# Rotating the keys from PSUM to PSUM, and stacking the queries by engine copies

**Profile.** One profiled execution on the slowest core, in us unless ns is written; L12 is line 12 of the kernel. 1 busy time (PEld: TensorE's weight loads), 2 busy tenths in 40 slices (PEclk: granted clock), 3 DMA queues, 4 the chain that ended last, 5 costly groups with the idle time before them and its releaser, 6 DMA issues. The chain is left out here.

```text
span 342.7 us, 5359 instructions; the slowest of 8 cores (337.3 to 342.7 us)
## 1 busy us (share of the span) xinstructions
PE 285.7 (83%) x1988; PEld 216.7 (63%) x1988; DVE 240.8 (70%) x327; ACT 147.5 (43%) x247; POOL 129.2 (38%) x115
## 2 busy tenths in 40 slices
PE   0799999696389988897994997999989758999980
PEld 0377778575256666565773566666767347899970
DVE  0695789999999999995352599689899633551115
ACT  1875662266611131453243354456566043533320
POOL 2387476667610377884000043040311011442223
PEclk9999999989699999998597598799999896999996
DMA  6936431334340012295999399798600000000001
GB/s 87 304 131 142 165 123 64 123 122 147 127 154 2 0 64 92 92 233 228 202 203 214 91 262 263 208 254 202 139 3 3 0 0 0 2 0 2 0 3 61
DMA packets 19002, 38.65 MB, mean 113 GB/s; under 512 B 2336, under 2 KB 4384, under 8 KB 18848
## 3 DMA queue, kind: packets, MB, share of 16 engines
q1 hardware_dynamic: 18976, 38.31, 41.3%
HBM read 27.81 MB, written 8.91 MB: 107 GB/s over the span
## 5 line engine op out<-in xcount | busy, mean ns | idle before, releaser
L938 ACT ACTIVATE at_probs<-ps 128x1024 f32<-128x1024 f32 (+7 forms) x64 | 38.6, 624 | 30.5 <-PE ps L846 29.7
L962 DVE TENSOR_TENSOR at_acc<-at_probs,at_acc 128x960 f32<-128x960 f32 (+14 forms) x60 | 48.5, 809 | 4.2 <-ACT at_probs L938 0.4
L433 PE MATMUL ps<-q_diag,pj_k_hi 128*128 128x256 f32 (+8 forms) x100 | 31.5, 383 | 15.7 <-ACT q_diag L551 8.4
L673 DVE TENSOR_TENSOR pj_run_max<-ps,pj_run_max 128x960 f32<-128x960 f32 (+14 forms) x60 | 39.6, 683 | 6.9 <-PE ps L438 6.3
L433 PEld LDWEIGHTS ps<-q_diag,pj_k_hi 128*128 128x128 f32 x100 | 19.7, 207 | 23.1 <-ACT q_diag L551 8.8
L807 POOL TENSOR_TENSOR at_w_abs<-at_w_abs,at_w_scale 128x512 f32<-128x512 f32 x4 | 5.7, 1418 | 74.7 <-DVE at_w_abs L970 74.7
L318 POOL TENSOR_TENSOR pj_rotated<-pj_proj,pj_rope_t 128x512 f32<-128x512 f32 x16 | 22.9, 1432 | 26.7 <-ACT pj_proj L522 25.7
L395 PE MATMUL ps<-wv_hi,xt_hi 128*128 128x512 f32 x64 | 30.7, 480 | 2.0 <-DVE wv_lo L627 2.0
L395 PE MATMUL ps<-xt_hi,wk_hi 128*128 128x512 f32 x64 | 29.1, 454 | 3.9 <-ACT pj_proj L522 3.9
L1233 DVE SCALAR_TENSOR_TENSOR v_all<-ps,s_gu,v_all 128x256 f32<-128x256 f32 x16 | 7.7, 483 | 31.7 <-PE ps L1136 30.1
L661 DVE TENSOR_TENSOR pj_rotated<-pj_rotated,pj_turned 128x512 f32<-128x512 f32 (+1 forms) x20 | 27.8, 1390 | 2.7 <-POOL pj_turned L324 2.3
(11 more groups left out here) (163 smaller groups left out, 704.4 us busy)
## 6 DMA issues: line engine op xcount, KB each, us to landing
parts<-pj_k_hi SPq DMA_DIRECT2D x16, 256.0 KB, 2.0
parts<-pj_k_lo SPq DMA_DIRECT2D x16, 256.0 KB, 2.1
xt_hi<-parts SPq DMA_DIRECT2D x15, 256.0 KB, 5.8
xt_lo<-parts SPq DMA_DIRECT2D x15, 256.0 KB, 6.5
v_all<-w_t SPq DMA_DIRECT2D x12, 256.0 KB, 7.9
x_raw<-x_t SPq DMA_DIRECT2D x6, 512.0 KB, 4.9
w_i<-w_ffn SPq DMA_DIRECT2D x4, 768.0 KB, 7.7
wk_hi<-parts SPq DMA_DIRECT2D x9, 256.0 KB, 4.7
```

The costliest lines, as they stand in the source:

```text
L433: nc.tensor.matmul(to, keys, q_diag[:, g, n * heads:(n + 1) * heads, TQ - made:], start=True, stop=False)
L673: nc.vector.tensor_tensor(there, here, there, ALU.max).then_inc(max_taken, 1)
L938: nc.scalar.activation(to, here[:, :, :, seen(e)], ACT.Exp, scale=SCALE).then_inc(exp_done, 1)
L962: nc.vector.tensor_tensor(a, p, a, ALU.add).then_inc(added, 1)
```

**Old kernel.**

| what | value |
| --- | --- |
| time, median of 3 runs | 342.81 us (342.8 to 343.22) |
| the profiled execution's own time | 344.49 us |
| span of its slowest core | 342.7 us |
| TensorE busy | 285.7 us (83%) |
| VectorE busy | 240.8 us (70%) |
| ScalarE busy | 147.5 us (43%) |
| GpSimd busy | 129.2 us (38%) |

**Reference program.**

```python
def _apply_rope(x, cos, sin):
    x1, x2 = (x[..., :d // 2], x[..., d // 2:])
    return concatenate([x1 * cos - x2 * sin, x1 * sin + x2 * cos], axis=-1)

q = split_heads(_bitlinear(x, w_q)); k = split_heads(_bitlinear(x, w_k)); v = split_heads(_bitlinear(x, w_v))
q = _apply_rope(q, cos, sin);        k = _apply_rope(k, cos, sin)
scores = einsum('bhqd,bhkd->bhqk', q, k) * scale          # then the causal mask
y = einsum('bhqk,bhkd->bhqd', softmax(scores), v)
x = layernorm(x + _bitlinear(y, w_o)); x = layernorm(x + ffn(x))
```

**Modification.** VectorE shuffles the halves of a tile from the product's bank into a fixed bank (TURN_BANK), makes the cosine product from the first and the sine product from the second; ACT's copy is gone, POOL adds, and products rotate over three banks. The maxima start beside the first tile of v2. The twelve DMAs that stacked the queries become copies by ACT, DVE and POOL. Key block 1 is loaded right after key block 0.

```diff
-SINE_BY_POOL = [u for u, (kind, b, g) in enumerate(ROTATED) if kind == "k" and (b == 2 and g % 2 or b == NB - 1)]
+RING = 3
+TURN_BANK = RING
-BESIDE.update({("v", 2, 1): 5, ("v", 2, 2): 5, ("v", 2, 3): 6})
+BESIDE.update({("v", 2, i): 4 for i in range(4)})
...
+        def bank_of(r):
+            return r if r < TB else (r - TB) % RING
...
+        def stacked(r, h):
+            part = q_lo if r == 2 else q_hi
+            return q_diag[r * HD:(r + 1) * HD, :, h, :], part[h * HD:(h + 1) * HD, :, :].bitcast(F32)
...
                 load_keys(sp, 0, parts, k_slots, k_loaded)
+                load_keys(sp, BLOCKS.index(1), parts, k_slots, k_loaded)
                 store_keys(3)
...
-                for r, part in enumerate((q_hi, q_hi, q_lo)):
-                    for h in range(HG):
-                        sp.dma_start(q_diag[r * HD:(r + 1) * HD, :, h, :].bitcast(F32),
-                                     part[h * HD:(h + 1) * HD, :, :].bitcast(F32)).then_inc(q_loaded, 16)
...
+                def add_parts(u):
+                    w, _ = tokens(u)
+                    pool.wait_ge(cos_done, u + 1)
+                    pool.wait_ge(sin_done, u + 1)
+                    nc.gpsimd.tensor_tensor(rotated[:, u % 2, 0:w], rotated[:, u % 2, 0:w], turned[:, u % 2, 0:w],
+                                            ALU.add).then_inc(rope_done, 1)
...
-                    at_least(pe, prod_copied, NUMBER[product] - 3)
+                    at_least(pe, values_copied, reused - turned_before)
+                    at_least(pe, cos_done, turned_before)
...
-                    nc.scalar.activation(proj[:, u % 2, 0:w], ps[:, r % 4, 0:w], ACT.Copy).then_inc(prod_copied, 1)
...
-                    if product in (("k", 1, 2), ("k", 1, 3)):
-                        place_queries(range(2 * i - 4, 2 * i - 2))
+                    if product in (("k", 1, 1), ("k", 1, 2)):
+                        place_queries(range(2 * i - 2, 2 * i))
...
+                def swap_and_cosine(u):
+                    r = NUMBER[ROTATED[u]]
+                    w, table = tokens(u)
...
+                    dve.wait_ge(prod_ready, r + 1)
+                    at_least(dve, sin_done, u)
+                    nc.vector.stream_shuffle(ps[:, TURN_BANK, 0:w], ps[:, bank_of(r), 0:w], swap).then_inc(swapped, 1)
...
+                    at_least(dve, split_hi, u - 1)
+                    at_least(dve, split_lo, u - 1)
+                    nc.vector.tensor_tensor(rotated[:, u % 2, 0:w], ps[:, bank_of(r), 0:w], table[:, 0, :],
+                                            ALU.mult).then_inc(cos_done, 1)
+
+                def by_sine(u):
+                    w, table = tokens(u)
+                    dve.wait_ge(swapped, u + 1)
+                    at_least(dve, rope_done, u - 1)
+                    nc.vector.tensor_tensor(turned[:, u % 2, 0:w], ps[:, TURN_BANK, 0:w], table[:, 1, :],
+                                            ALU.mult).then_inc(sin_done, 1)
...
                 for g in range(G):
                     negate_maxima(g)
+                    if g:
+                        nc.vector.tensor_copy(*stacked(*STACK_BY_DVE[g - 1])).then_inc(stacked_by_dve, 1)
...
+STACK_BY_ACT, STACK_BY_DVE, STACK_BY_POOL = [(0, 1), (0, 2), (0, 3), (1, 0)], [(1, 2), (1, 3), (2, 3)], [(2, 0), (2, 1), (2, 2)]
```

More of the change, by code:

```diff
@@ L91, with slot_of @@
 EARLY = 4
+FIRST_SLOTS = {0: 0, BLOCKS.index(1): 1, BLOCKS.index(3): 2, BLOCKS.index(2): 3}
+assert sorted(FIRST_SLOTS) == sorted(FIRST_SLOTS.values()) == list(range(NB)) and BLOCKS[0] == 0
+def slot_of(s):
+    return FIRST_SLOTS.get(s, s % NS)
 def load_keys(sp, s, parts, k_slots, k_loaded):
@@ L97, in load_keys @@
     for r, part in enumerate((0, 1, 0)):
-        sp.dma_start(k_slots[s % NS][r * HD:(r + 1) * HD].bitcast(F32),
-                     parts[part, g, b].rearrange("(j d) t -> d j t", d=HD)).then_inc(k_loaded[s % NS], 16)
+        sp.dma_start(k_slots[slot_of(s)][r * HD:(r + 1) * HD].bitcast(F32),
+                     parts[part, g, b].rearrange("(j d) t -> d j t", d=HD)).then_inc(k_loaded[slot_of(s)], 16)
 def project_program(nc, x_t, xq_t, w_t, rope, rope_q, hidden, parts, v_all, q_hi, q_lo, tail_rows, mask, ident16,
-                    ident, ones, mean_of, wv_hi, wv_lo, wk_hi, wk_lo, xt_hi, xt_lo, q_diag, x_raw, ps, k_slots, k_loaded, q_loaded, wo_loaded):
+                    ident, ones, mean_of, wv_hi, wv_lo, wk_hi, wk_lo, xt_hi, xt_lo, q_diag, x_raw, ps, k_slots, k_loaded, stacks, wo_loaded):
     with ExitStack() as ctx:
@@ L120, in project_program @@
         rope_own = sb("rope_own", [P, 2, TQ], F32)
-        proj = sb("proj", [P, 2, BLK], F32)
         turned = sb("turned", [P, 2, BLK], F32)
@@ L150, in project_program @@
         x_hi_done, x_lo_by_dve, x_lo_by_pool = sem("x_hi_done"), sem("x_lo_by_dve"), sem("x_lo_by_pool")
-        prod_ready, prod_copied = sem("prod_ready"), sem("prod_copied")
-        turn_done, cos_done, rope_done = sem("turn_done"), sem("cos_done"), sem("rope_done")
-        sin_by_dve, sin_by_pool = sem("sin_by_dve"), sem("sin_by_pool")
+        prod_ready, values_copied = sem("prod_ready"), sem("values_copied")
+        swapped, cos_done, sin_done, rope_done = sem("swapped"), sem("cos_done"), sem("sin_done"), sem("rope_done")
         split_hi, split_lo, diag_done = sem("split_hi"), sem("split_lo"), sem("diag_done")
@@ L157, in project_program @@
         neg_done, max_back, max_placed = sem("neg_done"), sem("max_back"), sem("max_placed")
+        stacked_by_act, stacked_by_dve, stacked_by_pool = stacks
         spans = maxima_beside()
@@ L220, in load_rope @@
                     else:
-                        sp.wait_ge(rope_done, TURN["k", b - 2, G - 1] + 1)
+                        sp.wait_ge(cos_done, TURN["k", b - 2, G - 1] + 1)
+                        sp.wait_ge(sin_done, TURN["k", b - 2, G - 1] + 1)
                     sp.dma_start(rope_t[:, b % 2], rope[b]).then_inc(rope_loaded[b % 2], 16)
@@ L275, in _ @@
                     sp.wait_ge(lo_stored[g], 16 * NB)
[L276 to L281, removed]
-                for r, part in enumerate((q_hi, q_hi, q_lo)):
-                    for h in range(HG):
-                        sp.dma_start(q_diag[r * HD:(r + 1) * HD, :, h, :].bitcast(F32),
-                                     part[h * HD:(h + 1) * HD, :, :].bitcast(F32)).then_inc(q_loaded, 16)
+                load_keys(sp, BLOCKS.index(3), parts, k_slots, k_loaded)
+                load_keys(sp, BLOCKS.index(2), parts, k_slots, k_loaded)
                 sp.wait_ge(prod_ready, NUMBER["v", 3, TB - 1] + 1)
@@ L363, in _ @@
                     if u is not None:
-                        by_cosine(u)
-                        if u in SINE_BY_POOL:
-                            by_sine(u)
+                        add_parts(u)
                     if pending is not None:
@@ L371, in _ @@
                         low_tokens(4, range(2 * product[2], 2 * product[2] + 2))
+                pool.wait_ge(max_ready, NM)
+                pool.wait_ge(split_lo, len(ROTATED))
+                for n, (r, h) in enumerate(STACK_BY_POOL):
+                    at_least(pool, stacked_by_pool, n)
+                    nc.gpsimd.tensor_copy(*stacked(r, h)).then_inc(stacked_by_pool, 1)
             @block.tensor
@@ L386, in part @@
                     out = slice(i * P, (i + 1) * P)
-                    to = ps[:, NUMBER[product] % 4, :]
+                    to = ps[:, bank_of(NUMBER[product]), :]
                     for n, (wp, xp) in enumerate(((0, 0), (0, 1), (1, 0))):
@@ L399, in multiply @@
                     kind, b, _ = product
-                    at_least(pe, prod_copied, NUMBER[product] - 3)
+                    r = NUMBER[product]
+                    reused = max(n for n in range(r) if bank_of(n) == bank_of(r)) + 1
+                    turned_before = sum(other in TURN for other in PRODUCTS[:reused])
+                    at_least(pe, values_copied, reused - turned_before)
+                    at_least(pe, cos_done, turned_before)
                     pe.wait_ge(w_lo_done, KC * (1 + "vkq".index(kind)))
@@ L513, in copy_values @@
                         act.wait_ge(w_lo_done, NW)
[L514 to L521, removed]
-                    nc.scalar.activation(proj[:, u % 2, 0:w], ps[:, r % 4, 0:w], ACT.Copy).then_inc(prod_copied, 1)
+                    nc.scalar.activation(v_all[:, b * TB + t, :], ps[:, bank_of(r), :], ACT.Copy).then_inc(values_copied, 1)
                 def high(u):
@@ L578, in place_maxima, with stack_queries @@
                                          ACT.Copy).then_inc(max_placed, 1)
+                def stack_queries(places):
+                    for r, h in places:
+                        nc.scalar.activation(*stacked(r, h), ACT.Copy).then_inc(stacked_by_act, 1)
                 TAIL_AT = {("k", 3, 1): 0, ("k", 3, 2): 1, ("v", 3, 0): 2, ("v", 3, 1): 3}
@@ L587, in _ @@
                         copy_values(b, i)
-                    else:
-                        copy(u)
```

(43 more changed lines are left out.)

**Outcome.** The edit saved 1.0% of the run time.

In 20 runs each the kernel took 341.2 us (median) against 343.55 us before: 0.990 of the time, 95% interval 0.988 to 0.993. That is 2 to 3 us of the 18 us forecast. The profiled execution took 342.2 us, its slowest core 340.2 us.

A forecast was written before the change was run, and what follows sets the result against it. VectorE was taken to set the pace from 60 us to the start of attention. Gains of 11 us (60 to 95 us), 4 us (95 to 165 us) and 3 us (stacked queries) sum to 18: 342.8 - 18 = 325 us, range 316 to 334.

The forecast's parts named there:

- What bounds the kernel before: From 60 us to the start of attention: VectorE sets the pace, busy 9.65 of 10 us in one stretch; TensorE waits.
- The price of a tile on VectorE: Per key tile in the rotation: shuffle plus two products with one operand in PSUM, 2.1 us instead of 3.8 us.
- The rival, products as slow as the old add: Rotation products reading PSUM take 1.5 us each, stack copies add 3 us: about 346 us; chance of slower 0.04.
- That VectorE's saved time becomes TensorE's: 60 to 95 us: VectorE gives back 14 us on key tiles, some 3 on queries; 11 of TensorE's 12.3 idle counted.
- The maxima stage: 95 to 165 us: two tiles of eight save 1.7 us each and some GpSimd waits go, about 4 us.
- The stacked queries: Before attention: engine copies remove a 5.0 us DMA wait, but three copies stand between VectorE's negations; 3 us counted.

**Why the prediction missed: the relieved engine ran into a loop of the same length.**

**What bounds the kernel before: right.** VectorE was busy with hardly a gap between 60 and 95 us (33.5 of 35 us), one key tile every 4.23 us, while TensorE was idle for 12.3 us.

**The price of a tile on VectorE: right.** The estimate was 2.1 us for a shuffle and two products with one operand in PSUM; they took 0.697 + 0.689 + 0.680 = 2.07 us. The rival, products as slow as the old add (1.5 us), did not come.

**That VectorE's saved time becomes TensorE's: the step that failed.** The prediction turned 17 us less work on VectorE into 11 us less idle time on TensorE. The work went (33.5 us of VectorE's busy time between 60 and 95 us became 17.7 us), the idle time stayed: 12.3 us became 11.6 us. The sum counted busy time and did not follow the tile round its buffers. The change moved the add to GpSimd, whose program runs "add of this tile, then low part of the tile before", while the next cosine may only overwrite its buffer of `rotated`, one of two, when that low part is done. So a tile takes cosine 0.69 + sine 0.68 + add 1.28 + low part 1.27 = 3.92 us plus hand-overs, 4.07 us in the trace, nearly the 4.23 us that VectorE's work alone took before. This is the main cause of the small gain: with a third buffer of `rotated`, and nothing else changed, the kernel took 320.6 us, 0.931 of before instead of 0.990, about 20 us less; with GpSimd's two operations in the other order and the same two buffers, 323.6 us (0.943). The cosine's own guard in the diff, which waits for the low part, together with the order in GpSimd's program, was enough to see it, and the durations could be estimated from the trace before: 0.684 us for each product from PSUM (the maximum of 512 columns), 1.31 us for GpSimd's low part, and for its add about the 1.43 us of its cosine product, which comes to 4.1 us.

The Trainium skill, page "Perfetto Trace Analysis", section "Optimization Strategy", says that a gap which keeps returning on the engine that should be full can mean too few buffers for the next tile. This trace agrees: VectorE stood idle for 16.4 us ahead of the sixteen key tiles' cosine products, and with the third buffer its waits for GpSimd's low parts were 0.6 us.

**The maxima stage: mis-sized, for the same reason.** Forecast 4 us; the stretch from the first to the last maximum became 0.5 us shorter (72.7 to 72.2), and 7.1 us shorter (to 65.6) with the third buffer. Between 96 and 170 us VectorE's cosine products still waited 6.2 us for GpSimd's low parts.

**The stacked queries: right in size.** Forecast 3 us; the hand-over from the last maximum to attention fell from 15.8 to 13.2 us. With the DMAs put back in place of the engine copies the kernel took 349.3 us, 1.013 of before, so no gain was left. The hand-over was then 18.6 us, 5.4 of those 8 us over the kernel after, and part of it is that SyncE now comes to these DMAs later; so the stack's own part is not separated from that of the load order.

**The range.** 316 to 334 us was made from the sum of the busy times. Once the loop is opened the time does fall into it (320.6 and 323.6 us), but partly by luck, as the terms are others: with the third buffer the stretch from the first shuffle to the first maximum became 16.8 us shorter (43.8 to 27.0) where 11 us were counted, the maxima 7.1 us where 4 were. What the range lacked was a rival in which VectorE ends up waiting rather than working.

Not settled: the first shuffle came 1.7 us later than before (51.4 to 53.1 us, medians of cores that differ by up to 5 us among themselves), with a 2.0 us wait of TensorE on the copy of a value tile ahead of it; whether the ring of three banks causes that was not tried.

**What to carry to other kernels.**

When work is taken off a full engine, work out the next bound as a loop, not only as the busy time of the next engine: write down, for one tile, every operation between one use of a buffer and the next use of it, on all engines and in their program order, and add the durations. If that sum is near the old pace, the gain is lost until a buffer is added or an operation moved. An engine that becomes idle "waiting for a helper" at a fixed distance, tile after tile, may sit in such a loop.

**What the runs showed of the hardware.**

An addition or subtraction on VectorE with both inputs in SBUF could take almost twice as long while GpSimd was working. The low part of the tokens, the same operation on the same tiles, took 1230 ns (median) before and 681 ns after. These are the tile's views, before and then after (minimum, median, maximum in ns):

```profile
L632 DVE TENSOR_TENSOR xt_lo<-x_raw,xt_hi x4: 1227/1230/1349, 68.5 to 77.4; 128x512 fp32r<-128x512 f32 x4
```

```profile
L640 DVE TENSOR_TENSOR xt_lo<-x_raw,xt_hi x4: 681/681/683, 70.1 to 80.1; 128x512 fp32r<-128x512 f32 x4
```

Before, GpSimd's operations overlapped them; after, GpSimd stood idle in the loop's gaps. The old adds of one key block, in the kernel before, show the same: those at 86.19 and 90.41 us took 1.63 us, that at 94.65 us, while GpSimd was idle from 94.07 to 96.08 us, took 0.69 us. It is not always VectorE that pays. With the third buffer, where GpSimd is busy for 13.0 of the 15 us from 60 to 75 us, VectorE's four low parts took 691 to 958 ns, and GpSimd's own low parts beside the last three took 1.74, 1.19 and 1.20 us, where tiles of the same shapes take 1.3 and 0.75 us a little later.

So part of VectorE's load before was this slowing: the old add and sine product took 1.46 and 1.64 us, the new products with one input in PSUM 0.68 to 0.69 us, also in the kernel with the third buffer. The Trainium skill, page "SBUF — State Buffer", section "Who interferes with whom", states that a VectorE instruction with two SBUF inputs contends with a GpSimd instruction that reads SBUF, and that one with at most one SBUF input, outside the 2-port modes, does not; these durations agree.
